# Causal attention: the triangle added by VectorE in its pass for the maximum, not by a product on TensorE

## The chip, the cores and the metric

One NeuronCore of a Trainium2 chip runs the whole program. The metric is the device time of one execution in microseconds. PE is TensorE (PEld its weight loads), DVE VectorE, ACT ScalarE, POOL GpSimd, SP the engine that issues the DMAs. PSUM is what PE writes and what DVE and ACT can read; SBUF is the large on-chip memory.

## What is computed

The reference is a chain of four layers on x of 4 batches, 256 tokens and 256 columns: attention with rotary positions, a block of causal attention with a mixture of 16 experts, cross attention, and a mixture of 32 experts. The change touches the causal attention alone (32 heads of 64 columns on 8 key heads, each shared by four):

```python
q, k = _rope(q, k)
k = jnp.repeat(k, g, axis=2)
v = jnp.repeat(v, g, axis=2)
scores = jnp.einsum('bqhd,bkhd->bhqk', q, k) / np.float32(np.sqrt(HEAD_DIM))
causal = jnp.tril(jnp.ones((S, S), bool))
scores = jnp.where(causal[None, None], scores, jnp.float32(-1e+30))
attn = jax.nn.softmax(scores, -1)
o = jnp.einsum('bhqk,bkhd->bqhd', attn, v).reshape(B, S, NHEADS * HEAD_DIM)
x = x + o @ wo
```

## The kernel before

`build` runs a setup (`load_and_set_up`) and then five stages one after the other; `causal_attention` is the second stage, after the first attention. It works on 64 **pairs** j: 4 batches with 16 pairs of heads. A pair has two **units** u = 2j and 2j + 1, one for each tile of 128 queries. A unit has two heads (a = 0, 1), and its tile i sees (i + 1) x 128 keys, so that the square above the diagonal of tile 0 is never computed and only the diagonal 128x128 block needs a triangle.

Each engine has its own instruction list, written out by hand as a loop over **steps** s, one per unit; a constant such as AT_TURN = 5 says at which step after its scores a unit or pair takes its next turn. Engines run their lists in order and wait for each other by semaphores alone. For one pair:

1. PE, step 2j: `scores(j)`. For each of the two tiles six matmuls (L956: three products of split operands, for each of two heads, each on 64 rows), then two matmuls of an identity with the triangle in bf16 (L960), which add -1e30 above the diagonal in PSUM. There is one set of PSUM banks for the scores, so PE first waits until all four exponentials of the pair before have read them (s_exp, L950).
2. DVE, step 2j: the reciprocal of the sums of pair j - 1 (L1095), then one negated maximum for each tile over both heads (L1100).
3. ACT, step 2j: copies transposed probabilities of an earlier pair (L1163); then the exponentials of head 0 for both tiles, at step 2j + 1 those of head 1 (L1174). Each reads PSUM and writes `prob` in SBUF, which has seven slots (PSLOTS); it waits until PE has transposed what was in the slot. Each is followed by the readout of its sum.
4. POOL, two steps later: probabilities times reciprocal, in place (L1226).
5. PE, five steps after the scores: transposes of the probabilities (L973); DVE copies one tile's (L1109), ACT the other's (L1163). At eight steps the product with the values (L988), which needs the bank that ACT empties at nine (oT, L1184); at eleven the output projection (L1003).

Between these PE projects queries for later pairs (L104; keys and values L925). DVE multiplies them by cosine and sine (`rotate`, L1058 and L1061), POOL adds (L1209), PE turns them (L942), ACT and DVE write the two parts (L1149, L1086). Some steps of a batch have no such projection. DVE also takes the norms of other batches at fixed steps (AT_NORM, AT_NEXT). In the first pairs two slots of `prob` hold products of the rotation.

Of the kernel before, what the change touches and what calls it, by code (L numbers as in the profile page):

```python
# [19 lines left out]
BF16 = mybir.dt.bfloat16  # L20
U8 = mybir.dt.uint8
U32 = mybir.dt.uint32
ACT = mybir.ActivationFunctionType
ALU = mybir.AluOpType
AX = mybir.AxisListType

P = 128
BATCH, SEQ, DIM, CTX = 4, 256, 256, 128
TILES = BATCH * SEQ // P
TPB = SEQ // P  # L30
# [2 lines left out]
BANK = 512  # L33
EPS = 1e-5
NEG = -1e30


A_HEADS, A_HD = 32, 8
# [7 lines left out]
B_HEADS, B_KV, B_HD, B_BASE = 32, 8, 64, 150000.0  # L46
# [14 lines left out]
def shape_constants():  # L61

    parts = {}
    parts["ident"] = np.eye(P)
    parts["causal"] = np.where(np.arange(P)[None, :] > np.arange(P)[:, None], NEG, 0.0)
    half = A_HD // 4
    f = np.float32(A_BASE) ** (-np.arange(half, dtype=np.float32) / np.float32(half))
    f = np.repeat(f, 2)
    parts["freq"] = np.tile(np.concatenate([f * np.tile([-1.0, 1.0], half), f]), (P, 1))
    half = B_HD // 2  # L70
    inv = np.float32(1.0) / np.float32(B_BASE) ** (np.arange(half, dtype=np.float32) / np.float32(half))
    ang = (np.arange(SEQ, dtype=np.float32)[:, None] * inv).reshape(TPB, P, half).transpose(1, 0, 2)
    parts["cos"] = np.concatenate([np.cos(ang), np.cos(ang)], -1).reshape(P, -1)
    parts["sin"] = np.concatenate([-np.sin(ang), np.sin(ang)], -1).reshape(P, -1)
    parts["expert"] = np.tile(np.arange(E_EXPERTS), (P, 1))
    at, where = 0, {}
    for name, a in parts.items():
        where[name] = (at, at + a.shape[1])
        at += a.shape[1]
    return np.concatenate(list(parts.values()), 1).astype(np.float32), where  # L80
# [46 lines left out]
def const(m, name):  # L127
    a, b = WHERE[name]
    return m.consts[:, a:b]
# [3 lines left out]
def load_and_set_up(nc, m, d):  # L133

    with ExitStack() as stack:
# [8 lines left out]
        with nc.Block() as block:  # L144
# [40 lines left out]
            @block.vector  # L185
            def _(dve):
                dve.wait_ge(m.s_consts, 16)
                dve.tensor_copy(m.ident_r[:], const(m, "ident"))
                dve.tensor_copy(m.ident_bf[:], const(m, "ident"))
                dve.tensor_copy(m.causal_bf[:], const(m, "causal"))  # L190
                dve.wait_ge(s_pos, 16)
                where = pos[:, :, :].rearrange("p t c -> p (t c)").unsqueeze(2).to_broadcast([P, TILES * 2, 4])
                for i in range(2):
                    f = const(m, "freq")[:, 4 * i:4 * i + 4].unsqueeze(1).to_broadcast([P, TILES * 2, 4])
                    dve.tensor_tensor(ang[:, i, :].rearrange("p (a j) -> p a j", j=4), where, f, ALU.mult).then_inc(s_step, 1)

                dve.wait_ge(s_step, 2)
                dve.tensor_scalar(ang[:, 1, :], ang[:, 1, :], float(np.pi / 2), None, ALU.add).then_inc(s_step, 1)
                dve.wait_ge(s_step, 3)

                dve.tensor_scalar(turns[:, :, :], ang[:, :, :], float(1 / TWO_PI), ROUND, ALU.mult, ALU.add).then_inc(s_step, 1)
                dve.wait_ge(s_step, 4)
                dve.tensor_scalar(turns[:, :, :], turns[:, :, :], -ROUND, None, ALU.add).then_inc(s_step, 1)
                for i, part in enumerate((TWO_PI_HI, TWO_PI_LO)):
                    dve.wait_ge(s_step, 5 + i)
                    dve.scalar_tensor_tensor(out=ang[:, :, :], in0=turns[:, :, :], scalar=-float(part), in1=ang[:, :, :],
                                             op0=ALU.mult, op1=ALU.add).then_inc(s_step, 1)
                dve.wait_ge(s_step, 7)
                dve.tensor_scalar(ang[:, :, :], ang[:, :, :], PI_DOWN, -PI_DOWN, ALU.min, ALU.max).then_inc(s_step, 1)
# [555 lines left out]
def causal_attention(nc, m, d):  # L765
# [12 lines left out]
    PSLOTS, OSLOTS = 7, 3  # L778
# [7 lines left out]
    START_ROPES = 4  # L786
# [50 lines left out]
    with ExitStack() as stack:  # L837
# [49 lines left out]
        def score(j, i):  # L887

            return ps[:, 0:2, i * P:(2 * i + 1) * P]

        with nc.Block() as block:
# [8 lines left out]
            def _(pe):  # L900
# [44 lines left out]
                def scores(j):  # L945

                    _, b, c, r, _, _ = place(TPB * j)
                    n = b * CHUNKS + c
                    if j:
                        pe.wait_ge(s_exp, 2 * TPB * j)  # L950
                    pe.wait_ge(s_side_rest, max(side("k", b), side("q", n)))
                    for i in range(TPB):
                        for q_part, k_part in ((0, 0), (0, 1), (1, 0)):
                            for a in range(2):
                                lo = a * B_HD
                                pe.matmul(score(j, i)[:, a, :], qT[lo:lo + B_HD, n % 2, q_part, r, i * P:(i + 1) * P],  # L956
                                          kT[lo:lo + B_HD, b % 2, k_part, c, 0:(i + 1) * P], start=(q_part + k_part == 0), stop=False,
                                          tile_position=(lo, 0))
                        for a in range(2):
                            mm = pe.matmul(score(j, i)[:, a, i * P:], m.ident_bf[:, :], m.causal_bf[:, :], start=False, stop=True)  # L960
                    mm.then_inc(s_score, 1)

                def turn(u):
# [45 lines left out]
                for s in range(FIRST, END):  # L1009
                    j = pair_at(s, 0)  # L1010
# [18 lines left out]
            def _(dve):  # L1029
# [61 lines left out]
                for s in range(FIRST, END + 1):  # L1091
                    j = pair_at(s, TPB)
                    if j is not None:
                        dve.wait_ge(s_exp, 2 * TPB * (j + 1))
                        dve.reciprocal(inv[:, TPB * j:TPB * (j + 1), :], total[:, TPB * j:TPB * (j + 1), :]).then_inc(s_inv, 1)  # L1095
                    j = pair_at(s, 0)
                    if j is not None:
                        dve.wait_ge(s_score, j + 1)
                        for i in range(TPB):
                            dve.tensor_reduce(nmax[:, TPB * j + i, :], score(j, i), AX.X, ALU.max, negate=True).then_inc(s_nmax, 1)  # L1100
                    j = pair_at(s, AT_ADD)
                    if j is not None and j % B_PAIRS == B_PAIRS - 1:
                        add_up(j // B_PAIRS)
                    j = pair_at(s, AT_TURN)
                    if j is not None:
                        dve.wait_ge(s_probT_ps, TPB * j + 1)
                        if j >= 3:
                            dve.wait_ge(s_pv, j - 2)
                        dve.tensor_copy(probT[:, j % 3, :, 0, 0:P],  # L1109
                                        ps[:, TRANS[0], 0:2 * P].rearrange("p (a n) -> p a n", a=2)).then_inc(s_probT, 1)  # L1110
                    p = projection_at(s - 1)
                    if p and p[0] != "v":
                        rotate(*p)
                    p = side_at(s - 1)
                    if p:
                        side_rest(*p)
                    for at, part in zip(AT_NORM, (h0_variance, h0_result, h0_square, h0_normalised)):
                        b = batch_at(s, at)
                        if b:
                            part(b)  # L1120
                    b = batch_at(s, AT_NEXT[0])
                    if b is not None:
                        rmsnorm_square(dve, m.c_rms, row(h0, b), b)
                    b = batch_at(s, AT_NEXT[1])
                    if b is not None:
                        rmsnorm_result(dve, m.c_rms, row(h0, b), row(h0, b), b)
# [3 lines left out]
            def _(act):  # L1130
# [26 lines left out]
                for s in range(FIRST, END):  # L1157
# [5 lines left out]
                        act.activation(probT[:, j % 3, :, :, P:], ps[:, TRANS[1], :].rearrange("p (a k n) -> p a k n", a=2, n=P), ACT.Copy)\  # L1163
                           .then_inc(s_probT_late, 1)
                    if 0 <= s < UNITS:
                        j, odd = divmod(s, TPB)
                        a = odd
                        act.wait_ge(s_nmax, TPB * j + TPB)
                        for i in range(TPB):
                            u = TPB * j + i  # L1170
                            if not odd and u >= PSLOTS:
                                act.wait_ge(s_probT_ps, u - PSLOTS + 1)
                            keys = (i + 1) * P
                            act.activation(prob[:, u % PSLOTS, a, 0:keys], score(j, i)[:, a, :], ACT.Exp,  # L1174
                                           bias=nmax[:, u, a:a + 1], accum_out=total[:, u, a:a + 1]).then_inc(s_exp, 1)
                    p = side_at(s if s < 0 else s - 1)
                    if p and s != 0:
                        evacuate_side(*p)
# [1045 lines left out]
def build(nc, d, out):  # L2224
    with ExitStack() as stack:
# [6 lines left out]
        m.neg_half = m.sb("neg_half", [P, TILES])  # L2232
        m.ident_bf = m.sb("ident_bf", [P, P], BF16)
        m.ident_r = m.sb("ident_r", [P, P], F32R)
        m.causal_bf = m.sb("causal_bf", [P, P], BF16)
        m.row0 = m.sb("row0", [P, P], BF16)
        m.ln_w, m.ff_ln_w = (m.sb(n, [P, KD]) for n in ("ln_w", "ff_ln_w"))
        m.s_d_weights, m.s_e_gate = m.sem("d_weights_in"), m.sem("e_gate_in")
# [75 lines left out]
```

## Time and profile before

| | before |
|---|---|
| median of 3 runs | 1378.56 us (1376.52 to 1378.83) |
| the profiled execution | 1378.11 us |
| its span | 1376.3 us |
| mean granted clock of TensorE | 0.973 |
| PE busy in the span | 1273.0 us (92%), 8184 matmuls |
| DVE busy | 714.1 us (52%) |
| ACT busy | 659.0 us (48%) |
| POOL busy | 532.6 us (39%) |

The span goes from the first to the last instruction of the profiled execution. A busy time is the time in which at least one instruction of the engine ran; matmuls overlap in the pipeline, so the start of the next group says more than the duration of one. The causal attention is the part from about 230 us (first scores) to 588 us (the last output projection).

### The profile page before, as it was taken

What the parts mean: (1) busy time and instruction counts of PE and PEld (TensorE: products, weight loads), DVE (VectorE), ACT (ScalarE), POOL (GpSimd) and SP (SyncE); (2) the same over time, 40 slices, a digit from 0 to 9 for tenths busy, and PEclk for the clock granted to TensorE, in tenths of its full rate; (3) what the DMA queues carried; (4) which work ended last, traced back from release to release, by engine and by line L of the source; (5) the groups of instructions that cost most, each with busy time, mean ns of one, the idle gap of its engine ahead of it and who ended that gap; (6) DMA issues with size and microseconds to landing.
All of it is one profiled execution on the core that took longest, in us unless ns stands there. A gap on an engine that the chain in (4) does not pass through costs nothing. (4 is left out here: it accounts for less than half of the span.)

```text
span 1376.3 us, 22701 instructions
## 1 busy us (share of the span) xinstructions
PE 1273.0 (92%) x8184; PEld 1017.5 (74%) x8184; DVE 714.1 (52%) x1609; ACT 659.0 (48%) x1668; POOL 532.6 (39%) x505
## 2 busy tenths in 40 slices
PE   5899987899999999978999999998999988999998
PEld 4666654667677676668888888788888877878885
DVE  5477634555656645354333333665566554633336
ACT  3776643555555555533443443365555553334333
POOL 3411005444534544324555555122322221455546
PEclk9999997899999999989999999999999998999999
DMA  7011101000000000051111110000000001333432
GB/s 234 20 36 32 31 9 47 1 1 1 1 2 1 1 1 1 1 176 47 46 46 46 46 53 16 20 2 1 1 1 1 1 1 58 104 107 111 120 88 92
DMA packets 43328, 55.22 MB, mean 40 GB/s; under 512 B 6593, under 2 KB 36033, under 8 KB 42977
## 3 DMA queue, kind: packets, MB, share of 16 engines
q1 hardware_dynamic: 43232, 53.97, 13.1%
q8 instruction: 58, 0.95, 0.3%
q14 instruction: 38, 0.30, 0.1%
HBM read 48.58 MB, written 1.18 MB: 36 GB/s over the span
## 5 line engine op out<-in xcount | busy, mean ns | idle before, releaser
L104 PE MATMUL ps<-c_hT,c_w_parts 128*128 128x512 f32 x768 | 181.8, 393 | 0.6 <-DVEq L1436 0.6
L104 PEld LDWEIGHTS ps<-c_hT,c_w_parts 128*128 128x128 f32 x768 | 143.6, 190 | 29.1 <-issue 0.7
L104 PE MATMUL ps<-e_hT,e_up 128*128 128x512 f32 x576 | 141.1, 398 | 0.1
L1492 POOL TENSOR_TENSOR c_act<-c_hidden,c_act 128x512 fp32r<-128x512 f32 x64 | 81.6, 1297 | 132.1 <-ACT c_act L1392 132.1
L1858 POOL TENSOR_TENSOR d_prob<-d_prob,d_inv 128x512 f32<-128x512 f32 x64 | 66.6, 1041 | 166.4 <-DVE d_inv L1813 166.1
L104 PEld LDWEIGHTS ps<-e_hT,e_up 128*128 128x128 f32 x576 | 110.0, 191 | 25.1 <-DVE e_hidden L2101 0.5
L1226 POOL TENSOR_TENSOR b_prob<-b_prob,b_inv 128x256 f32<-128x256 f32 (+1 forms) x128 | 103.4, 828 | 57.1 <-DVE b_inv L1095 57.0
L1174 ACT ACTIVATE b_prob<-ps,b_nmax 128x128 f32<-128x128 f32 (+1 forms) x256 | 105.0, 421 | 15.8 <-DVE b_nmax L1100 14.9
L1737 ACT ACTIVATE d_prob<-ps,d_nmax 128x256 f32<-128x256 f32 x128 | 59.5, 470 | 101.7 <-DVE d_nmax L1809 101.7
L1163 ACT ACTIVATE b_probT<-ps 128x512 f32<-128x512 f32 x64 | 38.2, 597 | 140.8 <-PE ps L973 140.8
L1389 ACT ACTIVATE c_sil<-ps 128x512 f32<-128x512 f32 x64 | 38.3, 598 | 136.2 <-PE ps L104 136.2
L696 DVE TENSOR_REDUCE a_nmax<-ps 128x2 fp32r<-128x512 f32 x128 | 81.5, 685 | 42.1 <-PE ps L583 41.9
L104 PEld LDWEIGHTS ps<-c_w_parts,c_act 128*128 128x128 f32 x768 | 96.3, 191 | 8.5 <-DVE c_gate L1259 5.0
L104 PE MATMUL ps<-c_w_parts,c_act 128*128 128x256 f32 x768 | 97.3, 282 | 5.6 <-DVE c_gate L1259 4.6
L1432 DVE TENSOR_TENSOR c_hidden<-c_sil,ps 128x512 f32<-128x512 f32 x64 | 43.9, 688 | 111.5 <-ACT c_sil L1389 111.3
L1100 DVE TENSOR_REDUCE b_nmax<-ps 128x2 f32<-128x256 f32 (+1 forms) x128 | 65.2, 550 | 62.0 <-PE ps L960 61.6
L2215 POOL TENSOR_TENSOR e_act<-e_gated,e_act 128x512 fp32r<-128x512 f32 x48 | 66.3, 1392 | 68.7 <-ACT e_act L2047 68.7
L721 ACT ACTIVATE a_prob<-ps 128x512 f32<-128x512 f32 x128 | 73.3, 606 | 36.8 <-PE ps L572 36.8
L956 PE MATMUL ps<-b_kT,b_qT 64*128 64x128 f32 (+1 forms) x768 | 76.4, 305 | 14.4 <-ACT b_prob L1174 14.4
L2101 DVE TENSOR_TENSOR e_hidden<-e_sil,ps 128x512 f32<-128x512 f32 x48 | 33.0, 687 | 103.2 <-ACT e_sil L2041 103.1
L1467 DVE SCALAR_TENSOR_TENSOR x<-ps,c_gate,x 128x256 f32<-128x256 f32 x128 | 53.1, 477 | 56.5 <-PE ps L104 56.5
L956 PEld LDWEIGHTS ps<-b_kT,b_qT 64*128 64x128 f32 x768 | 54.1, 189 | 37.6 <-ACT b_prob L1174 21.8
(330 smaller groups left out, 2887.4 us busy)
## 6 DMA issues: line engine op xcount, KB each, us to landing
c_w<-in_L_ffn_w SPq DMA_DIRECT2D x48, 256.0 KB, 3.1
e_raw<-in_e_blocks SPq DMA_DIRECT2D x24, 384.0 KB, 3.3
e_spread<-e_weights SPq DMA_DIRECT2D x16, 384.0 KB, 4.4
a_kz<-a_kT SPq DMA_DIRECT2D x128, 32.0 KB, 1.8
e_spread<-e_weights SPq DMA_DIRECT2D x16, 256.0 KB, 4.1
wq<-in_L_ffn_wq SPq DMA_DIRECT2D x1, 2048.0 KB, 11.5
wo<-in_L_ffn_wo SPq DMA_DIRECT2D x1, 2048.0 KB, 16.7
wq<-in_L_xattn_Wq SPq DMA_DIRECT2D x1, 2048.0 KB, 11.4
```

Source lines behind the costliest of these rows:

```text
L104: mm = pe.matmul(out, lhsT[a], rhs[b], start=start and n == 0, stop=stop and n == len(terms) - 1)
L696: dve.tensor_reduce(places[:, 2 * pair:2 * pair + 2, MAXROW], ps[:, s % BANKS, :].rearrange("p (c n) -> p c n", c=2), AX.X, ALU.max, negat ...
L721: act.activation(prob[:, h % PSLOTS, :], ps[:, BANKS + h % BANKS, :], ACT.Exp).then_inc(s_exp, 1)
L956: pe.matmul(score(j, i)[:, a, :], qT[lo:lo + B_HD, n % 2, q_part, r, i * P:(i + 1) * P], kT[lo:lo + B_HD, b % 2, k_part, c, 0:(i + 1) * P] ...
L1100: dve.tensor_reduce(nmax[:, TPB * j + i, :], score(j, i), AX.X, ALU.max, negate=True).then_inc(s_nmax, 1)
L1174: act.activation(prob[:, u % PSLOTS, a, 0:keys], score(j, i)[:, a, :], ACT.Exp, bias=nmax[:, u, a:a + 1], accum_out=total[:, u, a:a + 1]). ...
L1226: pool.tensor_tensor(p, p, inv[:, u, :].unsqueeze(2).to_broadcast([P, 2, keys]), ALU.mult).then_inc(s_prob, 1)
L1467: dve.scalar_tensor_tensor(out=x, in0=ps[:, 4 + n % 2 * 2 + i // 2, i % 2 * DIM:(i % 2 + 1) * DIM], scalar=g, in1=x, op0=ALU.mult, op1=ALU ...
L1492: pool.tensor_tensor(act_in[:, n % 2, 1, a, :], hidden[:, n % 2, a, :], act_in[:, n % 2, 0, a, :].bitcast(F32), ALU.subtract).then_inc(s_a ...
L1737: act.activation(prob[:, s % PSLOTS, a, :], score(s)[:, a * SEQ:(a + 1) * SEQ], ACT.Exp, bias=nmax[:, s, a:a + 1], accum_out=total[:, s, a ...
L1858: pool.tensor_tensor(p, p, inv[:, u, :].unsqueeze(2).to_broadcast([P, GQ, SEQ]), ALU.mult).then_inc(s_prob, 1)
L2215: pool.tensor_tensor(act_in[:, n % ACTS, 1, :], gated[:, n % GATED, :], act_in[:, n % ACTS, 0, :].bitcast(F32), ALU.subtract).then_inc(s_a ...
```

## The change

The constant `causal` becomes 256 columns wide: 128 zeros ahead of the triangle, so that it covers the keys of tile 1 whole and, from column 128, those of tile 0. The bf16 copy of the triangle and its products on PE go. In place of one maximum for each tile, DVE runs one instruction for each tile and head, `tensor_tensor_reduce`: it adds the constant to the scores, negates, writes the result to the slot of `prob` in SBUF, and keeps the minimum, which is the negated maximum. ACT's exponentials then read and write that slot in place, with scale -1 and the minimum as bias; they go by unit (both heads of a tile), not by head. PE's next scores wait for DVE's passes (s_nmax) and no longer for the exponentials (s_exp). The wait for a free slot moves from ACT to DVE, which also waits once, at j = 2, for the first four rotations, whose products lie in slots 4 and 5.

```diff
-    parts["causal"] = np.where(np.arange(P)[None, :] > np.arange(P)[:, None], NEG, 0.0)
+    past = np.zeros((P, P))
+    parts["causal"] = np.concatenate([past, np.where(np.arange(P)[None, :] > np.arange(P)[:, None], NEG, 0.0)], 1)
...
-                dve.tensor_copy(m.causal_bf[:], const(m, "causal"))
...
                     if j:
-                        pe.wait_ge(s_exp, 2 * TPB * j)
+                        pe.wait_ge(s_nmax, 2 * TPB * j)
                     pe.wait_ge(s_side_rest, max(side("k", b), side("q", n)))
                     for i in range(TPB):
                         for q_part, k_part in ((0, 0), (0, 1), (1, 0)):
                             for a in range(2):
                                 lo = a * B_HD
-                                pe.matmul(score(j, i)[:, a, :], qT[lo:lo + B_HD, n % 2, q_part, r, i * P:(i + 1) * P],
-                                          kT[lo:lo + B_HD, b % 2, k_part, c, 0:(i + 1) * P], start=(q_part + k_part == 0), stop=False,
-                                          tile_position=(lo, 0))
-                        for a in range(2):
-                            mm = pe.matmul(score(j, i)[:, a, i * P:], m.ident_bf[:, :], m.causal_bf[:, :], start=False, stop=True)
+                                mm = pe.matmul(score(j, i)[:, a, :], qT[lo:lo + B_HD, n % 2, q_part, r, i * P:(i + 1) * P],
+                                          kT[lo:lo + B_HD, b % 2, k_part, c, 0:(i + 1) * P], start=(q_part + k_part == 0), stop=(q_part == 1),
+                                               tile_position=(lo, 0))
                     mm.then_inc(s_score, 1)
...
                         dve.wait_ge(s_score, j + 1)
+                        if TPB * j + TPB > PSLOTS:
+                            dve.wait_ge(s_probT_ps, TPB * j + TPB - PSLOTS)
+                        if j == 2:
+                            dve.wait_ge(s_r, START_ROPES)
                         for i in range(TPB):
-                            dve.tensor_reduce(nmax[:, TPB * j + i, :], score(j, i), AX.X, ALU.max, negate=True).then_inc(s_nmax, 1)
+                            u = TPB * j + i
+                            for a in range(2):
+                                dve.tensor_tensor_reduce(out=prob[:, u % PSLOTS, a, 0:(i + 1) * P], in0=score(j, i)[:, a, :],
+                                                         in1=const(m, "causal")[:, (1 - i) * P:], scale=-1.0, scalar=FLT_MAX,
+                                                         op0=ALU.add, op1=ALU.min, accum_out=nmax[:, u, a:a + 1]).then_inc(s_nmax, 1)
...
-                        j, odd = divmod(s, TPB)
-                        a = odd
-                        act.wait_ge(s_nmax, TPB * j + TPB)
-                        for i in range(TPB):
-                            u = TPB * j + i
-                            if not odd and u >= PSLOTS:
-                                act.wait_ge(s_probT_ps, u - PSLOTS + 1)
-                            keys = (i + 1) * P
-                            act.activation(prob[:, u % PSLOTS, a, 0:keys], score(j, i)[:, a, :], ACT.Exp,
-                                           bias=nmax[:, u, a:a + 1], accum_out=total[:, u, a:a + 1]).then_inc(s_exp, 1)
+                        keys = (s % TPB + 1) * P
+                        for a in range(2):
+                            act.wait_ge(s_nmax, 2 * s + a + 1)
+                            p = prob[:, s % PSLOTS, a, 0:keys]
+                            act.activation(p, p, ACT.Exp, scale=-1.0, bias=nmax[:, s, a:a + 1], accum_out=total[:, s, a:a + 1])\
+                               .then_inc(s_exp, 1)
```

## Rows read from the trace of the kernel before

**Rows 1.** Busy time by stage: PE, PEld, DVE, ACT, POOL, granted clock, DMA, GB/s.

```profile
230.00:275.00 45.00, 35.66 (x253) 25.90 (x255) 24.82 (x72) 20.71 (x80) 18.14 (x21) 0.85 0.00 1
275.00:320.00 45.00, 45.00 (x328) 31.17 (x327) 22.73 (x55) 23.88 (x85) 20.69 (x22) 1.00 0.01 1
```

**Rows 2.** Timeline of PE: start, us, line, tiles; in brackets idle before and releaser.

```profile
403.77 1.03 PE L1003 MATMUL ps<-wo,b_oT 128*128 128x256 f32 x4
404.63 0.60 PE L942 MATMUL ps<-consts,b_qr 128*128 128x128 f32 x4
...
405.65 0.28 PE L960 MATMUL ps<-causal_bf,ident_bf 128*128 128x128 bf16 x2
405.86 0.62 PE L956 MATMUL ps<-b_kT,b_qT 64*128 64x256 f32 x6
406.42 0.28 PE L960 MATMUL ps<-causal_bf,ident_bf 128*128 128x128 bf16 x2
406.54 0.61 PE L973 MATMUL ps<-consts,b_prob 128*128 128x128 f32 x4
...
410.55 0.55 PE L956 MATMUL ps<-b_kT,b_qT 64*128 64x128 f32 x6
...
413.53 1.03 PE L1003 MATMUL ps<-wo,b_oT 128*128 128x256 f32 x4
414.95 0.55 PE L956 MATMUL ps<-b_kT,b_qT 64*128 64x128 f32 x6 [0.39 <-ACT b_prob L1174]
```

**Rows 3.** Waits from 225 to 580 us: who for whom, us, times, longest.

```profile
PE ps L956 <- ACT b_prob L1174: 14.4, 15, 3.3
```

**Rows 4.** Timeline of PE at the stage's start, and at 545 us.

```profile
234.74 0.90 PE L956 MATMUL ps<-b_kT,b_qT 64*128 64x128 f32 x6 [3.27 <-ACT b_prob L1174]
...
240.09 0.90 PE L956 MATMUL ps<-b_kT,b_qT 64*128 64x128 f32 x6 [2.01 <-ACT b_prob L1174]
...
545.45 0.55 PE L956 MATMUL ps<-b_kT,b_qT 64*128 64x128 f32 x6 [1.69 <-ACT b_prob L1174]
```

**Rows 5.** Groups by line and shape: busy us, mean ns of one, idle before.

```profile
L449 DVE TENSOR_TENSOR a_mul<-ps,rot 128x128 f32<-128x128 f32 x32 | 7.6, 280 | 0.0
L1061 DVE TENSOR_TENSOR b_mul<-ps,consts 128x256 f32<-128x256 f32 x76 | 28.3, 413 | 0.0
L2179 DVE TENSOR_TENSOR e_gated<-e_hidden,e_spread 128x512 f32<-128x512 f32 x48 | 48.9, 1038 | 1.3 <-POOL e_act L2215 1.3
L1174 ACT ACTIVATION_READ_ACCUMULATOR b_prob<-ps,b_nmax 128x1 f32 x256 | 52.5, 205 | 0.0
```

**Rows 6.** Timeline of all engines in a pair without a query projection.

```profile
566.12 1.02 DVE L1100 TENSOR_REDUCE b_nmax<-ps 128x2 f32<-128x256 f32 x2 [1.42 <-PE ps L960]
...
566.56 0.60 ACT L1163 ACTIVATE b_probT<-ps 128x512 f32<-128x512 f32 x1 [1.79 <-PE ps L973]
...
568.77 0.39 ACT L1184 ACTIVATE b_oT<-ps 128x256 f32<-128x256 f32 x1
568.93 0.18 DVE L1095 RECIPROCAL b_inv<-b_total 128x4 f32<-128x4 f32 x1 [0.77 <-ACT b_prob L1174]
...
568.95 0.55 PE L956 MATMUL ps<-b_kT,b_qT 64*128 64x128 f32 x6 [0.39 <-ACT b_prob L1174]
```

**Rows 7.** The same view in a pair with a query projection.

```profile
403.39 0.69 DVE L1086 SCALAR_TENSOR_TENSOR b_qT<-ps,b_qT 128x512 fp32r<-128x512 f32 x1 [1.47 <-ACT b_qT L1149]
...
404.33 0.68 DVE L1058 TENSOR_TENSOR b_mul<-ps,consts 128x512 f32<-128x512 f32 x1
...
404.93 0.75 DVE L1061 TENSOR_TENSOR b_mul<-ps,consts 128x256 f32<-128x256 f32 x2
```

**Rows 8.** Groups by line and shape: activations that read PSUM and SBUF.

```profile
L1389 ACT ACTIVATE c_sil<-ps 128x512 f32<-128x512 f32 x64 | 38.3, 598 | 136.2 <-PE ps L104 136.2
L1392 ACT ACTIVATE c_act<-c_hidden 128x512 fp32r<-128x512 f32 x64 | 40.2, 628 | 12.2 <-DVE c_hidden L1432 12.2
```

**Rows 9.** The page's second part: GB/s in 40 slices of the span.

```profile
GB/s 234 20 36 32 31 9 47 1 1 1 1 2 1 1 1 1 1 176 47 46 46 46 46 53 16 20 2 1 1 1 1 1 1 58 104 107 111 120 88 92
```

## What the change should do to the time

> **What bounds the kernel now.** I read the page first: its 40 slices put the causal attention between about 230 and 588 us, so everything here is about some 350 of 1376 us. In the table by stage PE is busy all of the 45 us from 275 to 320, while DVE and ACT are busy about half of them and POOL less [rows 1]. So the middle of the stage is PE's own pace, and what counts is how far one group of matmuls starts after the one before, not how long a matmul lasts (durations overlap). The timeline of PE alone gives that pace [rows 2]: the two causal products behind the first score group start at 405.65 and the next group at 405.86, so they hold PE for 0.21; those behind the second group start at 406.42 and the transposes of the probabilities (L973) at 406.54, another 0.12. A head pair thus spends 0.33 us on the triangle.
>
> PE is not always its own bound. The list of waits has 14.4 us, in 15 waits, in which the scores of the next pair stood for ACT's exponentials L1174 [rows 3]. They are of two kinds. At the start of the stage the pipeline is empty and nothing covers the chain from scores to maximum to exponentials to the next scores: 3.27 and 2.01 us in the first two pairs [rows 4]. Later it is the pairs without a query projection: 410.55 to 414.95, a period of 4.40, ends in a wait of 0.39 [rows 2]. There are nine like it. In truth more is lost: after an output projection (L1003) PE goes on after 0.86 us if nothing holds it (403.77 to 404.63), and here 413.53 to 414.95 is 1.42, so 0.56 is lost [rows 2]. One more, 1.69, stands behind a burst of normalisation work on DVE [rows 4].
>
> **The change part by part.** *Causal products.* 256 of them go, four in each of 64 pairs: 64 x 0.33 = 21.1 us, all on the path wherever PE is the bound. From below, each is worth at least the 0.06 of the second couple (0.12 for two), 0.24 a pair and 15.4 in all; from above, each the 0.105 of the first couple, 26.9. I take the measured 0.33, since both couples are in every pair. The Trainium skill, "VectorE: DVE Perf Modes", section on the TRN2 errata, counts a matmul as the larger of 60 cycles and its columns plus six, at 2.4 GHz: 134 cycles or 56 ns for these. By that estimate the 256 would be worth 14.3 us and the time would be 6.8 us above mine; the trace's first couple costs nearly twice as much, and I go by the trace.
>
> *The wait of PE.* scores(j) no longer waits for the four exponentials of the pair before but for the four passes of DVE (s_nmax), because the exponentials now read SBUF. What does the wait now cost? I put zero at the start of DVE's reduction in a pair that waits [rows 6]: 566.12. The copy of the transposed probabilities on ACT starts at +0.44 and ends at +1.04, the exponentials run until +2.65 (oT starts there), and the next scores start at +2.83, of which 0.56 is loss: PE would be ready at +2.27. The new passes must therefore be done by +2.27.
>
> *The pass of DVE.* Two reductions over both heads (1.02 us together [rows 6]) become four instructions that read PSUM and a constant in SBUF, write SBUF, and keep a minimum. The trace has no such instruction. The nearest are two-input operations with PSUM and SBUF sources: 280 ns for 128x128 and 413 ns for 128x256 [rows 5]; two of the latter in a row take 0.75 [rows 7], so each hides about 0.08 of the next. From below: 2 x 0.28 + 2 x 0.41 less three overlaps of 0.08, or 1.15. From above, if each needs a readout of the minimum as dear as ACT's readout of its sum, 205 ns [rows 5], with no overlap: 1.39 + 4 x 0.205 = 2.2. I take 1.5, nearer to the low end, because ACT's readout too mostly overlaps: four exponentials with four readouts take from +1.04 to +2.65, 0.40 each. 1.5 leaves 0.7 us of room to +2.27, and even 2.2 just fits. So in the nine light pairs the whole 0.56 goes: 5.0 us.
>
> *What is late next there.* After the change a light pair lasts 4.40 - 0.56 - 0.33 = 3.51. DVE's queue still has the reciprocal of pair j-1 ahead of the pass of pair j, and that waits for all exponentials of j-1: it starts at 568.93, +2.81, and takes 0.18 [rows 6], before the next pass can start at +3.51 in any case; 0.5 to spare. PE's product with the values waits for oT, which ACT writes after the same exponentials: it ends at +3.04, and PE is there well after its next scores, at +2.27 plus a score group of about 1. Each has half a microsecond or more.
>
> *At the start.* In the first two pairs PE now waits for the pass (1.5) instead of reduction plus exponentials (1.02 + 1.6 + 0.1 of hops): 1.2 less in each, 2.4 of the 5.28. PE works slowly there (six score matmuls 0.90 against 0.55 later [rows 2, 4]; granted clock 0.85 over the stretch from 230 to 275, a mean of time at 2.4 GHz and time at 1.2 [rows 1]), which I leave as it is. The three waits that are neither these, nor the nine, nor the 1.69 make 14.4 - 5.28 - 3.5 - 1.69 = 3.9, and all have other PE work after them by which the pass can end: gone. Of the 1.69, the exponentials' 1.6 go, but the pass is 0.5 longer and DVE's burst does not shift with PE's 0.33: 0.8 saved.
>
> *Exponentials.* Same four a pair, now in place in SBUF; the order on ACT changes (both heads of a tile, then the next tile), so that 0.1 moves from the even to the odd step. From SBUF a 512-wide activation takes 628 against 598 ns from PSUM [rows 8], so 0.03 each, 0.12 a pair: it comes out of the room above and costs nothing. Without that cover it would be 64 x 0.12 = 7.7 us. The Trainium skill, same page and section, has ScalarE at 224 fixed cycles from SBUF against 172 from PSUM at 1.2 GHz, an estimate of 43 ns each and 11 us over all if uncovered; the row shows less, and neither reaches the path.
>
> *Added waits.* DVE now waits for the slot of the probabilities (s_probT_ps); behind it stand its passes, its copies and the rotations, and PE's scores wait for those. The transposes that it wants are ahead of scores(j) in PE's own order, so the wait for s_score already covers it. The same holds for s_r: scores(0) needs all four first rotations. In the pairs with a query, DVE's longer pass runs in time in which it waits 1.47 us for ACT [rows 7].
>
> *Setup.* One copy less on DVE, off the path. The constants load grows by 128 columns, 65.5 KB, ahead of all other loads: at the 234 GB/s of the first slice 0.3 us [rows 9], added.
>
> **Sum**, against the profiled execution's own 1378.11 (0.45 below the median): 21.1 + 5.0 + 2.4 + 3.9 + 0.8 - 0.3 = 32.9 saved, 1345.2.
>
> **The rivals.** *A, the wait moves.* The reciprocal and oT still tie PE to the exponentials, two places further on; if my room of 0.5 us is not there (DVE's queue is in order, and a late copy pushes both), the waits come back in full and only the products are saved: 21.1 - 0.3, 1357.3. For it: the room is as small as the waits. Against: in rows 6 each link has some.
>
> *B, slower: the pass itself is the bound.* If the fused pass costs like the dearest steady two-input operation on DVE, 1.04 us [rows 5], four take 4.2. A light pair then needs scores 1.0 + hop 0.2 + 4.2 + hop 0.1 = 5.5 against 4.40; a pair with a rotation needs 4.2 + 0.69 + 1.35 + copy and reciprocal 0.5 = 6.7 against about 5.8 [rows 7]. At about 1 us a pair this is +64 less the start's gain, some 1435. It decides from a total of 2.3 us in light pairs, and loses to the old kernel from about 3.3. Between lies a tie: at 3.2, no gain. The Trainium skill, "VectorE: DVE Perf Modes", section "Two Vector instructions with no wait between them", says that an instruction with an accumulator output is two instructions; no row here shows one on DVE. My upper bound of 2.2 is the same thing, priced by ACT's row.
>
> *C, the clock.* With shorter gaps in the first 20 us, PE could be granted the full clock sooner. The stretch had 0.85 with 35.66 us busy [rows 1]: at 1.00 that is 5.3 us less, 1340.
>
> **How the numbers follow.** Forecast 0.68 (1339 to 1351, the bounds of the products), A 0.15, C 0.08, B 0.05, the tie 0.04. The range reaches from C with a little of the upper bound of the products to just above A: 1337 to 1360. A measurement here tells 0.2%, 2.8 us, from no change. Faster 0.91, same 0.04, slower 0.05.
>
> **What would show it.** Right: no L960; L956 groups followed by each other after about 0.5 us; light pairs at 3.5; no wait of L956 for L1174, and hardly one for DVE's new line. The pass at 0.25 to 0.35 and 0.4 to 0.5 us. Wrong: waits of L956 for the new line in every light pair (pass over 2.3), L988 waiting for oT (A), or DVE busy throughout (B).

## The result and the profile after

The changed kernel takes 1338.01 us (median; 1336.79 to 1339.85) against 1377.64 us (1376.52 to 1378.83) for the kernel before on the same chip: a ratio of 0.9713, with a 95% interval from 0.9696 to 0.9730, or 39.6 us less. The forecast was 1345.2, with 1337 to 1360 as its range. The profiled execution took 1337.83, 0.2 below the median, so it stands for the others, and the traces are set against each other as they are.

The gain is all in the one stage: its last output projection starts at 546.07 instead of 585.72, 39.65 earlier, and what follows lasts as long as before within 0.7 us. From the page of the kernel after, the busy times:

```profile
PE 1243.5 (93%) x7928; PEld 1001.3 (75%) x7928; DVE 727.1 (54%) x1992; ACT 661.9 (50%) x1668; POOL 532.7 (40%) x505
```

The table by stage of the kernel after, for the two stretches of [rows 1]:

```profile
230.00:275.00 45.00, 40.15 (x289) 28.96 (x289) 32.26 (x147) 27.34 (x101) 24.15 (x27) 0.92 0.00 1
275.00:320.00 45.00, 45.00 (x336) 33.00 (x335) 27.92 (x121) 28.07 (x99) 21.32 (x24) 1.00 0.01 1
```

PE is still busy all of the second stretch, and DVE went from 22.73 to 27.92 of 45 us: the middle of the stage is still PE's own. At the start PE is busy for 40.15 instead of 35.66, and the granted clock rose from 0.85 to 0.92. PE's timeline, against [rows 2]:

```profile
400.49 1.03 PE L1002 MATMUL ps<-wo,b_oT 128*128 128x256 f32 x4
401.35 0.60 PE L943 MATMUL ps<-consts,b_qr 128*128 128x128 f32 x4
401.88 0.95 PE L957 MATMUL ps<-b_kT,b_qT 64*128 64x128 f32 x12
402.76 0.66 PE L972 MATMUL ps<-consts,b_prob 128*128 128x128 f32 x4
403.35 0.87 PE L987 MATMUL ps<-b_probT,b_v 128*64 128x256 f32 x8
...
405.86 1.03 PE L1002 MATMUL ps<-wo,b_oT 128*128 128x256 f32 x4
406.82 0.95 PE L957 MATMUL ps<-b_kT,b_qT 64*128 64x128 f32 x12
...
410.33 0.95 PE L957 MATMUL ps<-b_kT,b_qT 64*128 64x128 f32 x12
```

The two score groups are now one group of twelve, and the transposes (L972) start 0.88 after it. A light pair, 406.82 to 410.33, lasts 3.51 without a wait where [rows 2] had 4.40 with one. Laid side by side, the pair starts of the two traces part by 0.41 to 0.49 us in most of the 64 pairs, by 0.9 in each of the nine light pairs, and by 9.5 over the first six.

What PE waited for, from 225 to 560 us, in the place of the 14.4 us of [rows 3]:

```profile
PE ps L957 <- DVE b_nmax L1105: 3.8, 4, 2.3
PE ps L998 <- DVE inner L1071: 2.2, 2, 1.1
PE ps L957 <- DVE b_qT L1085: 1.9, 2, 1.1
PE ps L943 <- DVE b_qT L1085: 1.4, 4, 0.6
```

The second line is new. L998 clears the bank Y at a batch's first projection, and waits for DVE to have added the batch before. The new pass of DVE (L1105), its readouts, and the exponentials (L1177) by shape:

```profile
L1177 ACT ACTIVATE b_prob<-b_prob,b_nmax 128x256 f32<-128x256 f32 x128 | 63.3, 498 | 0.0
...
L1177 ACT ACTIVATE b_prob<-b_prob,b_nmax 128x128 f32<-128x128 f32 x128 | 49.7, 391 | 8.1 <-DVE b_nmax L1105 8.0
L1105 DVE CUSTOM_DVE_ANT_0 b_prob<-ps,consts 128x256 f32<-128x256 f32 x128 | 48.9, 421 | 0.0
...
L1105 DVE CUSTOM_DVE_ANT_0 b_prob<-ps,consts 128x128 f32<-128x128 f32 x128 | 31.7, 286 | 20.5 <-PE ps L957 20.2
...
L1105 DVE DVE_READ_ACCUMULATOR2_ANT b_nmax<- 128x1 f32 x256 | 21.5, 84 | 0.0
```

The pass takes 286 and 421 ns, close to the 280 and 413 of the plain two-input operations in [rows 5]. The light pair from 527.12 in all engines shows the passes end to end, and what comes next:

```profile
527.12 0.95 PE L957 MATMUL ps<-b_kT,b_qT 64*128 64x128 f32 x12
...
527.56 0.18 DVE L1094 RECIPROCAL b_inv<-b_total 128x4 f32<-128x4 f32 x1 [0.78 <-ACT b_prob L1177]
...
528.12 0.29 DVE L1105 CUSTOM_DVE_ANT_0 b_prob<-ps,consts 128x128 f32<-128x128 f32 x1 [0.37 <-PE ps L957]
...
529.23 0.08 DVE L1105 DVE_READ_ACCUMULATOR2_ANT b_nmax<- 128x1 f32 x1
...
530.63 0.56 PE L957 MATMUL ps<-b_kT,b_qT 64*128 64x128 f32 x6
```

From the first pass to the last readout's end is 1.19 us (528.12 to 529.31), and the next scores start 1.32 after that, so there is ample room. The reciprocal ends 0.37 before its pass can begin: near, but not late.

### The profile page after: what moved, and what is told of

It is laid out like the page before. It is cut to its first block and busy times, and to the rows that moved or that the text cites. A ratio compares the mean times of both kernels' runs of the same rounds, so it can differ in the third digit from the quotient of the medians.

```text
span 1336.0 us, 22574 instructions
## 1 busy us (share of the span) xinstructions
PE 1243.5 (93%) x7928; PEld 1001.3 (75%) x7928; DVE 727.1 (54%) x1992; ACT 661.9 (50%) x1668; POOL 532.7 (40%) x505
## 3 DMA queue, kind: packets, MB, share of 16 engines
q1 hardware_dynamic: 43232, 54.03, 13.4%
## 5 line engine op out<-in xcount | busy, mean ns | idle before, releaser
L1177 ACT ACTIVATE b_prob<-b_prob,b_nmax 128x128 f32<-128x128 f32 (+1 forms) x256 | 112.9, 445 | 8.1 <-DVE b_nmax L1105 8.0
L1392 ACT ACTIVATE c_sil<-ps 128x512 f32<-128x512 f32 x64 | 38.3, 598 | 135.4 <-PE ps L106 135.4
L1105 DVE CUSTOM_DVE_ANT_0 b_prob<-ps,consts 128x128 f32<-128x128 f32 (+1 forms) x256 | 75.8, 353 | 20.5 <-PE ps L957 20.2
L106 PE MATMUL ps<-e_act,e_down 128*128 128x512 f32 x288 | 75.1, 398 | 3.3 <-POOL e_act L2218 2.9
L1212 POOL TENSOR_TENSOR b_qr<-b_mul 128x512 f32<-128x512 f32 x31 | 40.8, 1316 | 86.9 <-DVE b_mul L1060 86.9
```

The lines of the kernel that those rows point to most:

```text
L106: mm = pe.matmul(out, lhsT[a], rhs[b], start=start and n == 0, stop=stop and n == len(terms) - 1)
L1105: dve.tensor_tensor_reduce(out=prob[:, u % PSLOTS, a, 0:(i + 1) * P], in0=score(j, i)[:, a, :], in1=const(m, "causal")[:, (1 - i) * P:], s ...
L1177: act.activation(p, p, ACT.Exp, scale=-1.0, bias=nmax[:, s, a:a + 1], accum_out=total[:, s, a:a + 1])\
```

## The experiments

The first question was why a pair gained 0.44 and not 0.33. Theory S says that it is the place of the products: they are whole-array work between score groups that use half of the array (64 of its 128 rows). Its rivals are that the scores only got faster because ACT no longer reads PSUM beside them (contention), and that the products' own work costs that much; the texts below call either of them Theory C, which is not rival C of the prediction. The other runs are on the waits and on the room of DVE. Times are medians, each beside the kernel before on the same chip.

**The products away, the rest as before.** The first two runs divide the change: in this one ACT still reads PSUM and PE waits for it.

```
-  kT[...], start=(q_part + k_part == 0), stop=False,
+  kT[...], start=(q_part + k_part == 0), stop=(q_part == 1),
   tile_position=(lo, 0))
-  for a in range(2):
-      mm = pe.matmul(score(j, i)[:, a, i * P:], m.ident_bf[:, :], m.causal_bf[:, :], start=False, stop=True)
```

> The kernel before without its 256 causal products on TensorE and nothing in their place: the triangle is left out, everything else (two reductions a pair, exponentials from PSUM, PE's wait for them) stays. In the changed kernel a score group takes 0.88 us to the transposes behind it, against 1.37 before, and all 64 pairs became 0.44 us shorter, where I had 0.33. Theory S, the products cost more than their own pitch because they stand between groups that run on half the array: the scores take 0.88 here too, 64 x 0.43 = 28 us less, about 1350, and the light pairs keep their 0.56 of loss (period about 3.95). Theory C, the products cost the 0.33 that their starts show and the rest came from ACT no longer reading the score banks: scores near 1.04, 21 us less, about 1356.

Measured 1349.83 against 1377.04, ratio 0.9808 [0.9791, 0.9825]: 27.2 less. Its profiled execution took 1355.18, 5 above its median, so its total is not used, only single rows. PE's timeline:

```profile
397.88 0.95 PE L956 MATMUL ps<-b_kT,b_qT 64*128 64x128 f32 x12
398.77 0.66 PE L971 MATMUL ps<-consts,b_prob 128*128 128x128 f32 x4
...
401.72 0.95 PE L956 MATMUL ps<-b_kT,b_qT 64*128 64x128 f32 x12 [0.26 <-ACT b_prob L1172]
```

The 0.89 for twelve score matmuls is there with ACT on PSUM too, so it belongs to the products, not to the new source of the exponentials. The light pair is 3.84 and still waits. I expected about 3.95: it lost 0.56, more than the others, as there the products also stood in the chain from the scores to the exponentials that the next scores wait for.

**The change with PE's wait put back.**

```
-  pe.wait_ge(s_nmax, 2 * TPB * j)
+  pe.wait_ge(s_exp, 2 * TPB * j)
```

> The changed kernel with one line put back: PE's next scores wait for the exponentials of the pair before (s_exp), as in the kernel before, and not for the passes. If the wait is worth what the trace of the change shows (about 7 us in the first six pairs, 0.45 in each of nine light pairs, about 1.5 around the last batch): 12 us more, about 1350. If the room of half a microsecond in the chain did it all and the wait itself is never last: no difference, 1338.

Measured 1347.21, ratio 0.9792 [0.9775, 0.9810]. Against 1338.01 the wait's release is worth about 9 us, where I expected 12; that was measured on another occasion, but the two traces agree: from the first pair's start to the last's they part by 9.7. The list of waits, and a light pair in PE's timeline:

```profile
PE ps L957 <- ACT b_prob L1177: 13.1, 15, 3.3
```

```profile
411.30 0.95 PE L957 MATMUL ps<-b_kT,b_qT 64*128 64x128 f32 x12
...
415.27 0.95 PE L957 MATMUL ps<-b_kT,b_qT 64*128 64x128 f32 x12 [0.39 <-ACT b_prob L1177]
```

The 15 waits are back, and the light pair lasts 3.97, not 3.51: the 0.46 is what the release gives there.

**The same products, behind both score groups.** In the kernel before, all 256 products stay, but the four of a pair come after its twelve score matmuls.

```
   kT[...], start=(q_part + k_part + i == 0), stop=False, tile_position=(lo, 0))
+  for i in range(TPB):
       for a in range(2):
-          mm = pe.matmul(..., m.causal_bf[:, :], start=False, stop=True)
+          mm = pe.matmul(..., m.causal_bf[:, :], start=False, stop=(i == TPB - 1))
```

> The kernel before with the same 256 products, but all four of a pair after both score groups, in place of two after each. Same count of matmuls, one break between half-array and whole-array work less. Theory S: the twelve score matmuls run through in about 0.88 and the four products take 0.25 to 0.35, so 0.13 to 0.2 less a pair, 8 to 13 us in all: about 1365 to 1369. Theory C, cost by count: no difference, 1377.6.

Measured 1360.24, ratio 0.9892 [0.9871, 0.9912]: 16.8 less with every product still there, more than the 8 to 13 that I expected. PE's timeline, and then the line of before with which a pair there begins:

```profile
399.58 0.95 PE L956 MATMUL ps<-b_kT,b_qT 64*128 64x128 f32 x12
400.47 0.40 PE L961 MATMUL ps<-causal_bf,ident_bf 128*128 128x128 bf16 x4
400.70 0.61 PE L974 MATMUL ps<-consts,b_prob 128*128 128x128 f32 x4
```

```profile
405.17 0.55 PE L956 MATMUL ps<-b_kT,b_qT 64*128 64x128 f32 x6
```

Scores 0.89 and four products 0.23 make 1.12, where before takes 1.37 from this line to its transposes at 406.54 [rows 2]. The order of the groups alone is worth 0.25 a pair.

**Each product twice.** In the kernel before, each couple is issued twice, in its old place.

```
+  for turn_of in range(2):
       for a in range(2):
-          mm = pe.matmul(..., m.causal_bf[:, :], start=False, stop=True)
+          mm = pe.matmul(..., m.causal_bf[:, :], start=False, stop=turn_of == 1)
```

> The kernel before with every causal product issued twice (256 more, in the same places, no new break; -2e30 in place of -1e30). Theory S: a product behind another costs only its own columns, about 0.056 us, 14 us more, about 1392. Theory C: each costs what the removed ones were worth, 0.08 to 0.11, 21 to 28 us more, about 1399 to 1406.

Measured 1390.91, ratio 1.0108 [1.0090, 1.0127]: 13.9 more for 256 more products, or 54 ns each, as Theory S had it. PE's timeline:

```profile
404.04 0.55 PE L956 MATMUL ps<-b_kT,b_qT 64*128 64x128 f32 x6
404.52 0.40 PE L961 MATMUL ps<-causal_bf,ident_bf 128*128 128x128 bf16 x4
404.85 0.62 PE L956 MATMUL ps<-b_kT,b_qT 64*128 64x256 f32 x6
405.40 0.40 PE L961 MATMUL ps<-causal_bf,ident_bf 128*128 128x128 bf16 x4
405.63 0.61 PE L974 MATMUL ps<-consts,b_prob 128*128 128x128 f32 x4
```

Four products hold PE for 0.33 where half-array scores follow and for 0.23 where whole-array transposes follow, 0.10 apart; the six-matmul groups take 0.48 and 0.55 here, 1.03 together against 0.88 undivided. By this run, 13.9 of the 27.2 that removing the products gave is their own work and 13.3 the break that they made; by the run before, 16.8 is the order and 10.4 the rest. Each of these differences is known to some 2.5 us, so the break is worth 13 to 17 us, half of the gain or more.

**Three and six more reads of the scores.** In the changed kernel, before the last of the four passes, DVE also takes three (then six) plain maxima over 256 scores, about 0.33 each. The passes of a pair then end after about 2.2 (three) and 3.2 (six).

```
+  for more in range(3 if i and a else 0):
+      dve.tensor_reduce(spare[:, more:more + 1], score(j, i)[:, a, :], AX.X, ALU.max)
   dve.tensor_tensor_reduce(...)
```

> The changed kernel with three more reductions over 256 scores (as the old maximum, one head each, result not used) ahead of the last of the four passes of every pair, on DVE: about 3 x 0.34 = 1.0 us more in front of PE's next scores. In the changed kernel's light pair the passes end 1.3 us before PE's next scores start. Theory room (what I worked out: 2.27 us for the passes, of which they take 1.2): hidden in the middle of the stage, only the first pairs and the few around the norms of the next batch get later, 2 to 6 us more than the changed kernel's 1338. Theory chain (rival A: the reciprocal and oT leave half a microsecond at most): the nine light pairs and those near them lose 0.5 each at least, 8 us or more.

> The same with six more reductions, 2.0 us in front of PE's next scores, passes of 3.2 us in all. Theory room: beyond the point of 2.3 to 2.5 us, so every light pair now waits 0.7 to 0.9 us for DVE and the pairs with a rotation begin to (DVE's own work there is 3.2 + 2.5 against 5.4): 15 to 30 us more than 1338. If DVE's pass could not become the bound (rival B's loop worked out wrongly): less than 8 us more.

Measured 1349.88 (ratio 0.9802 [0.9787, 0.9817]) and 1383.38 (ratio 1.0045 [1.0029, 1.0060]): 12 and 45 more than the change, where I had 2 to 6 and 15 to 30. The lists of waits of the first, then of the second:

```profile
PE ps L958 <- DVE b_nmax L1108: 7.5, 4, 3.3
PE ps L999 <- DVE inner L1072: 5.8, 3, 2.3
```

```profile
PE ps L958 <- DVE b_nmax L1108: 23.0, 19, 4.3
PE ps L944 <- DVE b_qT L1086: 7.9, 7, 1.7
PE ps L999 <- DVE inner L1072: 7.5, 3, 3.3
```

With three, the pair starts stay level with the change's through the middle, most light pairs among them; the lateness is 5.3 in the first six pairs, 2.7 and 2.8 at two batch ends, and some 2 near the end, 13.4 in the trace. Of the 5.3 half is waits; the rest goes with a lower granted clock (0.76 over these pairs, against 0.85 in the change). The room of a light pair is thus as large as it was put, but the start and the batch ends have none. With six, 19 waits for the maximum appear and some rotations are late too: the change would be 0.45% slower than the kernel before. Here too most pairs with a rotation in the middle of a batch stay level; of the 44.8 us in the trace, 8.9 are in the first six pairs and nearly all the others around the batch ends.

**The batch's addition ahead of the passes.** The addition that closes a batch is split; its half that reads PSUM goes ahead of DVE's passes, and the addition to x stays behind.

```
+  j = pair_at(s, AT_ADD)
+  if j is not None and j % B_PAIRS == B_PAIRS - 1:
+      add_up(j // B_PAIRS)          # inner += bank Y
   ...                               # the four passes
   if j is not None and j % B_PAIRS == B_PAIRS - 1:
-      add_up(j // B_PAIRS)
+      add_to_x(j // B_PAIRS)        # x += inner
```

> The changed kernel with the first half of the batch's closing addition on DVE (the one that empties the output bank, which PE waits for at the start of the next batch) ahead of the passes, and the second half left behind them. The changed kernel has two waits of 1.08 us of PE for this addition, which the kernel before has not. If they are the passes' doing: 2 us less, about 1336. If DVE is late there anyway from the norms ahead of it, the wait moves to the passes: no difference.

Measured 1333.82, ratio 0.9692 [0.9679, 0.9705]. At the first batch end of the changed kernel (all engines; the passes end at 331.94), and then PE's timeline of this run at the same place:

```profile
331.86 0.69 DVE L1071 TENSOR_TENSOR inner<-ps,inner 128x512 f32<-128x512 f32 x1
...
332.61 0.39 PE L998 MATMUL ps<-ident_bf,b_zero_bf 128*128 128x512 bf16 x1 [1.08 <-DVE inner L1071]
```

```profile
332.32 0.44 PE L972 MATMUL ps<-consts,b_prob 128*128 128x128 f32 x2
332.73 0.39 PE L998 MATMUL ps<-ident_bf,b_zero_bf 128*128 128x512 bf16 x1
```

The wait is gone. As the two kernels had been timed on different occasions, both were run once more on one chip:

> The changed kernel as it is, on the same chip as the next run, since the two were timed on different occasions so far: 1336 to 1340.

> The kernel with the batch's closing addition split and its PSUM half ahead of the passes, beside the changed kernel on one chip. If the trace's pair starts tell the whole, it is 2.1 to 2.4 less than the run before it; if the first times (1333.82 against 1338.01) were the same on one chip, 4.2 less; if the difference was that of two occasions, none.

Measured 1337.32 (ratio 0.9708 [0.9694, 0.9721]) and 1335.75 (0.9695 [0.9677, 0.9712]): 1.6 less, with intervals that overlap. In this pair of traces as in the first one, the pair starts gain 1.1, 1.1 and 0.3 at the three batch ends, 2.4 together, and nothing elsewhere. So the gain is some 2 us by the traces, and the times alone don't establish it.

**The product with the values ahead of the transposes**, on top of that:

```
   scores(j)
-  turn(s - AT_TURN)
   values(j)
+  turn(s - AT_TURN)
```

> The same as e7, and PE makes its products with the values (half the columns of the array) directly behind the scores (half its rows), before the transposes (whole array), so that one change between halves and whole goes from every pair. If each such change costs about 0.1 us, as the products in the middle did: 6 us less than e7. If the change between half rows and half columns costs as much: no gain. Against it: the transposes come 0.8 us later, and ACT's copy and exponentials behind them, which the next product with the values waits for; in the light pairs, where half a microsecond is free, this loses 0.3 us each, 3 us.

Measured 1357.00, ratio 0.9849 [0.9834, 0.9864], 23 more than without it, far beyond the 3 that I had against it. From its list of waits:

```profile
PE ps L987 <- ACT b_oT L1194: 11.8, 18, 1.7
PE ps L943 <- DVE b_qT L1089: 8.4, 20, 1.6
```

The product with the values now comes before oT is out, and the rotations' transposes are late behind it. The order in which PE does the transposes first is what covers both.

## Why the prediction held, and where its steps failed

The direction was right, and so were both parts of the mechanism: PE's own pace is shorter without the products, and the wait for the exponentials goes. The sum gave 32.9 us and 39.6 were measured, 6.7 more. The measured 1338.01 lies 1 us below the band of 1339 to 1351 that had most of the chance, and 1 us above the low end of the range. That end came from rival C, and what brought the time there was mostly the price of the products, so that the range held is in part luck. The steps:

- **"A head pair thus spends 0.33 us on the triangle": mis-sized.** It is 0.43 in the run without products (27.2 / 64) and 0.44 in the changed trace: about 28 us by the pair starts instead of 21.1, above even my upper bound of 26.9. I counted the time between the starts of the products and of what followed, but not what they did to their neighbours. In before the two score groups take 0.48 and 0.56 (405.17 to 405.65, 405.86 to 406.42), 1.04 together, and now 0.88, 0.16 less; the transposes (L972) now hold PE for 0.59 instead of 0.53, since they follow half-array work: 0.33 + 0.16 - 0.06 = 0.43. The run with the products last shows that it is the order: 16.8 us less for the same matmuls.

  The Trainium skill, "TensorEngine Tiling (Array Packing)", section "Tiling Modes", says that changing the tiling mode drains TensorE. The runs agree as far as a change has a price: around its scores a pair changed four times between half-array and whole-array work and now does so twice, so the 13 to 17 us of the break are 0.10 to 0.13 for each of 128 changes, and the 0.33 and 0.23 of the doubled products differ by 0.10 too. The products are bf16 and the scores f32, but the step of type is not what costs: the 0.33 and the 0.23 both have it, and a change behind an f32 output projection costs 0.10 without it (next point but one). Nor is it the scores' fp32r operands, as the whole-array projection of the queries has them too: four transposes hold PE for 0.36 and 0.41 ahead of it in before (the latter from 227.86 to 228.27), and for 0.54 ahead of scores (404.63 to 405.17). That the array is drained, rather than its weights loaded late, is not shown.
- **The price by the formula of the Trainium skill** ("VectorE: DVE Perf Modes", the TRN2 errata), 56 ns or 14.3 us, agrees with the 54 ns and 13.9 us of an added product. It is the price of one more matmul of the same kind, not of a group between others; going by it, the sum would have been further off.
- **"0.56 is lost" in a light pair: mis-sized, the period right.** The 3.51 came out exactly, from 0.45 and 0.44 instead of 0.56 and 0.33. My floor of 0.86 after an output projection was read where a rotation's whole-array transposes follow; before scores it is 0.96 (405.86 to 406.82), the same 0.10. The trace of before had this too, from this line to the scores at 410.55 [rows 2], and I passed over it:

```profile
409.59 1.03 PE L1003 MATMUL ps<-wo,b_oT 128*128 128x256 f32 x4
```

  Nine light pairs gave 4.1, not 5.0.
- **The pass: within its bounds, near the low one.** 1.19 against 1.5 and a low end of 1.15. The readout is there as an instruction of its own, as the Trainium skill has it ("VectorE: DVE Perf Modes", section "Two Vector instructions with no wait between them"), but its 84 ns lie beside the next pass: the two narrow passes at 528.12 and 528.33 start 0.21 apart.
- **The start: two pairs right, two wrong, and the clock beside them.** The 2.4 of the first two pairs is what their waits gave (3.27 and 2.01 became 2.29 and 0.55). The waits of the next two, 1.31 and 1.74, I let go wholly; 1.14 and 0.60 are left:

```profile
233.08 0.96 PE L957 MATMUL ps<-b_kT,b_qT 64*128 64x128 f32 x12 [2.29 <-DVE b_nmax L1105]
...
235.38 1.65 PE L957 MATMUL ps<-b_kT,b_qT 64*128 64x128 f32 x12 [0.55 <-DVE b_nmax L1105]
...
245.38 0.96 PE L957 MATMUL ps<-b_kT,b_qT 64*128 64x128 f32 x12 [1.14 <-DVE b_qT L1085]
...
248.70 0.95 PE L957 MATMUL ps<-b_kT,b_qT 64*128 64x128 f32 x12 [0.60 <-DVE b_nmax L1105]
```

  The four sum to 4.6 against 8.3 before, 3.7 less where I had 2.4 + 3.05 = 5.45. Yet the first six pairs are 9.5 shorter, 6.9 beyond the products' 6 x 0.44, so 3.2 are neither products nor waits. The granted clock makes up for them: this is rival C in part (0.92 over its stretch, not 1.00), beside the forecast rather than in its place. The granted clock is a mean of time at 2.4 GHz and time at 1.2, so a stretch times what its clock lacks to 1.00 estimates what the lower level cost. From the first scores to the seventh pair that is 6.8 in before (32.53 us at 0.79) and 3.5 after the change (23.03 at 0.85).

  Half of this lies ahead of the fifth pair: 5.1 in before (21.42 us at 0.76) and 3.4 after (15.55 at 0.78). It is 3.4 in all five traces in which PE waits for the passes and nothing is added to them (the change twice, the split addition twice, the values first), and 5.0 to 5.2 in the seven others. So this half goes with the shorter waits. The other half is a second fall of the clock between the fifth pair and the seventh. The tables by stage for that stretch, of before, of the change, of the products last, and of the values first:

```profile
251.35:262.46 11.11, 9.37 (x69) 6.60 (x70) 7.52 (x26) 5.18 (x20) 6.71 (x8) 0.85 0.01 2
```

```profile
245.38:252.86 7.48, 6.88 (x63) 5.05 (x63) 7.31 (x37) 4.51 (x18) 4.14 (x6) 1.00 0.00 0
```

```profile
248.44:257.67 9.23, 7.24 (x71) 5.41 (x71) 7.63 (x26) 5.16 (x20) 5.13 (x6) 1.00 0.00 1
```

```profile
247.72:257.61 9.89, 8.27 (x61) 6.42 (x62) 7.70 (x38) 5.33 (x22) 5.30 (x7) 0.83 0.00 0
```

  At 1.00 none of the time was at 1.2 GHz. That the shorter waits prevent this second fall is not shown, and two runs speak against it: with the products last PE waits 1.32 and 2.00 ahead of the fifth and the sixth pair, as long as in before, and there is no second fall; with the values first it waits 1.13 and 0.76, much as in the change, and there is one. With PE's wait put back (1.29 and 1.44) there is none. What decides it stays open, and these 1.7 us of the gain may be luck.
- **"The three waits ... gone": they did not go.** Beside the 1.31 and 1.74 above, the third, 0.88 (at 560.15 in before), is still 0.71 (at 523.61), so the three gave 1.5 of the 3.9. I had the pass covered by other work of PE. But two of the three are now waits for the turned queries (b_qT, L1085), a chain that I did not look at; it is not the pass that holds it, as the two are 1.8 together with three more reads in the pass, against 1.9 without.
- **The 1.69 behind the burst, 0.8 saved: too little.** 1.3 went; a wait for the maximum of 0.38 is left.
- **A wait that I did not name.** I listed what is queued behind DVE's longer pass as copies, rotations and PE's scores, and left out the batch's closing addition, for which PE's L998 waits: 1.0 us lost at each of two batch ends. The split addition shows it.
- **Setup, 0.3 added:** can't be told; the first scores start at 229.83 instead of 229.93, but in the twelve traces anywhere from 227.9 to 232.2.

Set together: some 28 from the products, 4.1 from the light pairs, 6.9 from the start, 1.3 from the burst, less 2.0 at the batch ends: 38.3 of the 39.65. The rest lies in single pairs that were not taken apart. The products, the start and the burst came out larger than I had them, the light pairs smaller, and the batch ends were missing, so the 6.7 is what is left of errors that partly cancel.

**The rivals.** A, the wait moves: no wait of L987 for oT beyond 0.3 us in all appears; the reciprocal's room is 0.37 where I had 0.5. B, the pass is the bound: at 1.19 it is far from it. "At 3.2, no gain" measured 0.45% [0.29, 0.60] slower, but that this came so near is in part luck: B put the loss into the light pairs and the pairs with a rotation, and in the run most pairs with a rotation lose nothing, while the start and the batch ends lose much. There the loss also begins sooner than the 2.3 I gave.

## What to carry to other kernels

Price a group of matmuls that is to go by the starts of its neighbours on both sides, not by the gap it fills: here, whole-array products between half-array scores cost at least as much again as their own work, and putting them beside other whole-array work gave 16.8 of the 27.2 us without removing any. When an engine's pass grows, list every instruction behind it in its queue, the rare ones at batch ends too, and ask who waits for each. And in a pipeline's first microseconds a shorter wait can be worth more than itself, as the clock came back to 2.4 GHz sooner here; but compare several traces before a change of the clock is put down to the change of the kernel.

## What was not expected of the hardware

- Between half-array and whole-array matmuls some 0.10 us go at a change, of about the same size in three places: behind the products (0.33 against 0.23), behind the output projection (0.96 against 0.86), and over the whole kernel (13 to 17 us for 128).
- DVE's pass that adds, writes and keeps a minimum costs 6 to 8 ns more than a plain two-input operation, and its readout of 84 ns costs nothing beside the next pass.
- The exponentials take 498 and 391 ns from SBUF, against 474 and 368 from PSUM in the same groups of before: 24 and 23 ns more, near the 0.03 us of [rows 8], and it stayed off the path.
